# Final scale-and-shift of two layer norms moved from VectorE to ScalarE in a fused attention and mixture-of-experts block, with the order of work planned anew

### What does this kernel compute?

```python
def _layernorm(x, axis=-1, eps=1e-05):
    m = jnp.mean(x, axis=axis, keepdims=True)
    v = jnp.var(x, axis=axis, keepdims=True)
    return (x - m) / jnp.sqrt(v + eps)

# x: (8, 512, 128) f32; 16 heads of 8; 8 experts (128 -> 256 -> 128), the best 2 for each token, and one shared expert
x = _layernorm(x + attention(x, Wq, Wk, Wv, Wo))      # causal, with rotary positions
...
x = _layernorm(x + ffn(x))
# in ffn:
shared_out = jnp.einsum('tsh,shd->td', jax.nn.silu(sg) * su, sw2)
logits = xf @ router_w.T + experts_bias
rw, sel = jax.lax.top_k(logits, K)                    # K = 2, then softmax over the two
...
return (moe_out + shared_out).reshape(b, l, d)
```

### Which lines change?

The subtraction of the mean and the multiplication by the reciprocal deviation become one ScalarE activation per tile, `Identity(x * rstd + shift)`, with `shift = -mean * rstd` (128x4 numbers), which VectorE makes in one small instruction. ScalarE's activations carry the waits and the releases that VectorE's had, and VectorE's next statistics wait for them. COST prices the parts anew, and the numbers of AT and LATER are all replaced, so that the order is another one on every engine. The arithmetic on TensorE, the DMAs and their sizes are as before.

```diff
-AT = dict(routed0=0.11, routed1=-0.09, routed2=0.03, stay=0.1, values=2.52, v=8.37, rows1=-1.34, maxima1=1.39,
-          heads_T0=1.01, heads_T1=4.31, out_T=6.35, out=-38.83, ln1_stats=-3.2, ln1=5.7, x1_T=-16.93, router=8.19,
-          weights=3.57, load_residual=-23.7, load_x=-50.23, x_T=-54.28, project0=-51.68, project1=-52.47, rope=-52.45,
-          rest=-46.59, low=-40.26, store_parts=5.53, stack0=-57.52, stack1=-22.66, rows0=-13.29, maxima0=-7.97,
-          count=-21.0, rank=6.22, scatter=17.87, scatter_step=0.06, shared=12.74, shared_step=2.41, routed=32.73,
-          margin=1.5, apart=0.36, T=-2.05, tanh=2.03, glu=0.68, down=1.08, stored=4.0, weight_late=7.4, gather=6.73,
-          gather_step=2.44, combine=-1.3, lull_from=-11.19, lull_to=16.8, lull=1.63, routed_last_but_one=-0.76,
-          routed_last=-11.25, apart_last=2.76, gather_last=17.6, gather_step_last=0.08, combine_last=-35.06)
+AT = dict(routed0=-6.48, routed1=3.23, routed2=-3.64, stay=0.1, values=2.52, v=8.82, rows1=-10.18, maxima1=20.0,
+          heads_T0=1.98, heads_T1=4.31, out_T=5.02, out=-34.43, ln1_stats=0.03, ln1=3.68, x1_T=-35.32, router=2.11,
+          weights=16.39, load_residual=-26.49, load_x=-33.81, x_T=-42.72, project0=-48.39, project1=-43.25,
+          rope=-53.29, rest=-48.68, low=-42.6, store_parts=2.86, stack0=-57.61, stack1=-22.38, rows0=-10.65,
+          maxima0=3.64, count=-27.44, rank=15.56, scatter=24.31, scatter_step=0.14, shared=53.0, shared_step=4.4,
+          routed=39.36, margin=1.5, apart=0.04, T=-1.65, tanh=2.52, glu=-8.87, down=1.98, stored=0.31,
+          weight_late=12.21, gather=6.83, gather_step=2.44, combine=-1.24, lull_from=-10.3, lull_to=15.65, lull=1.63,
+          routed_last_but_one=-3.83, routed_last=-11.42, apart_last=3.58, gather_last=24.62, gather_step_last=0.03,
+          combine_last=-38.44)
...
-             low=(1160, 1280), heads_T=(803, 910), ln1_stats=(2120, 2260), ln1=(1030, 1140), router=(1955, 2060),
+             low=(1160, 1280), heads_T=(803, 910), ln1_stats=(2120, 2260), ln1=(70, 190), router=(1955, 2060),
...
+            def layernorm_end(src, sh, rs, dst, dst_sem):
+                for t in range(T):
+                    act.activation(dst[:, t, :], src[:, t, :], ACT.Identity, bias=sh[:, t:t + 1], scale=rs[:, t:t + 1])\
+                       .then_inc(dst_sem, 1)
+
+            def layernorm1_end(s):
+                act.wait_ge(shift1_done, s + 1)
+                if s >= X1RING:
+                    g = group_of[s - X1RING]
+                    act.wait_ge(scattered[g % 2], 16 * scatters_before(g))
+                    act.wait_ge(acc_done, T * (s - X1RING + 1))
+                layernorm_end(r1, shift, rstd, x1[:, s % X1RING, :, :], x1_sb)
+
+            def layernorm2_end(s):
+                act.wait_ge(shift2_done, s + 1)
+                if s > 0:
+                    act.wait_ge(out_done, s * 16)
+                layernorm_end(acc[:, s % ACCRING, :, :], shift2, rstd2, y_sb, y_sb_done)
...
-            def layernorm_end(n, src, m, rs, rstd_sem, dst, dst_sem):
+            def layernorm_shift(n, m, rs, rstd_sem, sh, shift_sem):
                 dve.wait_ge(rstd_sem, n + 1)
-                for t in range(T):
-                    dve.tensor_scalar(dst[:, t, :], src[:, t, :], m[:, t, 0:1], rs[:, t:t + 1],
-                                      ALU.subtract, ALU.mult).then_inc(dst_sem, 1)
+                dve.scalar_tensor_tensor(out=sh[:, :], in0=m[:, :, 0], scalar=-1.0, in1=rs[:, :], op0=ALU.mult, op1=ALU.mult)\
+                   .then_inc(shift_sem, 1)
 
             def layernorm1_stats(s):
+                if s > 0:
+                    dve.wait_ge(x1_sb, T * s)
                 dve.wait_ge(*filled("out", s, 0))
...
             def layernorm2_stats(s):
+                if s > 0:
+                    dve.wait_ge(y_sb_done, T * s)
                 layernorm_stats(s, acc[:, s % ACCRING, :, :], stats2, mv2, veps2, ln2_chain, var2)
```

More of the change, by code:

```diff
@@ L42 @@
[L42 to L57, removed]
@@ new lines @@
+LATER = {("act", "T"): -17.04, ("act", "down"): 5.58, ("act", "ln1"): 2.38, ("act", "out"): -19.92, ("act", "rest"):
+         5.03, ("act", "rope"): 3.07, ("act", "scores"): -1.52, ("act", "stack_first"): -0.68, ("act",
+         "tanh"): -0.49, ("act", "v"): -18.41, ("act", "values"): -68.26, ("act", "weights"): 16.7, ("act",
+         "x1_T"): 15.32, ("act", "x_T"): 26.75, ("dve", "combine"): 1.03, ("dve", "count"): -6.81, ("dve",
+         "glu"): -0.13, ("dve", "heads_T"): 6.94, ("dve", "ln1"): 4.44, ("dve", "ln1_stats"): -37.01, ("dve",
+         "ln2"): 10.43, ("dve", "ln2_stats"): -1.5, ("dve", "low"): -28.23, ("dve", "max"): 1.31, ("dve",
+         "max_rows"): -5.15, ("dve", "project"): 10.11, ("dve", "rank"): -7.26, ("dve", "rest"): 1.07, ("dve",
+         "rope"): -13.43, ("dve", "router"): -6.38, ("dve", "weights"): 22.74, ("pe", "count"): 14.8, ("pe",
[3 rows of a table added]
+         "values"): 4.55, ("pe", "x1_T"): -5.4, ("pe", "x_T"): 1.03, ("pool", "gather"): 4.55, ("pool",
+         "ln1"): -18.45, ("pool", "ln2"): 6.79, ("pool", "low"): -12.31, ("pool", "rest"): -17.84, ("pool",
+         "rope"): -3.76, ("pool", "scatter"): -0.63, ("pool", "scores"): -10.39, ("pool", "shared_rows"):
+         3.54, ("sp", "load_residual"): 18.2, ("sp", "load_rows"): 6.98, ("sp", "load_x"): 2.66, ("sp",
+         "maxima"): -20.86, ("sp", "out_rows"): 15.74, ("sp", "stack"): -6.7, ("sp", "store_parts"): 23.77,
+         ("sp", "store_rows"): 6.46, ("sp", "weight"): -29.29}
@@ L64 @@
     act=dict(x_T=(490, 620), rope=(960, 1080), rest=(960, 1080), stack_first=(635, 3200), v=(490, 620), values=(490, 620), out=(490, 620),
-             x1_T=(490, 620), weights=(110, 220), T=(160, 300), tanh=(275, 410), down=(173, 300), scores=(480, 620)),
+             x1_T=(490, 620), weights=(110, 220), T=(160, 300), tanh=(275, 410), down=(173, 300), ln1=(700, 840), ln2=(700, 840), scores=(480, 620)),
     dve=dict(project=(1200, 1310), max=(690, 800), max_rows=(1085, 1180), rope=(1160, 1250), rest=(1160, 1250),
-             low=(1160, 1280), heads_T=(803, 910), ln1_stats=(2120, 2260), ln1=(1030, 1140), router=(1955, 2060),
+             low=(1160, 1280), heads_T=(803, 910), ln1_stats=(2120, 2260), ln1=(70, 190), router=(1955, 2060),
              weights=(490, 600), count=(560, 660), rank=(1480, 1590), glu=(790, 900), combine=(2340, 2340),
-             ln2_stats=(1390, 1510), ln2=(1030, 1140)),
+             ln2_stats=(1390, 1510), ln2=(70, 190)),
     pool=dict(rope=(2310, 2380), rest=(2090, 2160), low=(2090, 2160), scores=(365, 440), scatter=(1010, 4700),
@@ L303, in needs @@
             if kind == "out":
-                return [("act", "out", s, 0), ("dve", "ln1", s - 1, 0), ("sp", "load_residual", s, 0)]
+                return [("act", "out", s, 0), ("act", "ln1", s - 1, 0), ("sp", "load_residual", s, 0)]
             if kind == "x1_T":
-                return [("dve", "ln1", s, 0)] + [("pe", "gate", step_of[("shared", s - 2, t)]) for t in range(T) if s >= 2]
+                return [("act", "ln1", s, 0)] + [("pe", "gate", step_of[("shared", s - 2, t)]) for t in range(T) if s >= 2]
             if kind == "router":
@@ L340, in needs @@
                 return [("dve", "router", s, 0)]
+            if kind == "ln1":
+                found = [("dve", "ln1", s, 0)]
+                if s >= X1RING:
+                    g = group_of[s - X1RING]
+                    found += [("pool", "scatter", g, *tile) for tile in tiles_in[g]]
+                    found += [("pool", "shared_rows", step_of[("shared", s - X1RING, t)]) for t in range(T)]
+                return found
+            if kind == "ln2":
+                return [("dve", "ln2", s), ("sp", "out_rows", s - 1)]
             if kind == "tanh":
@@ L354, in needs @@
             if kind == "ln1_stats":
-                return [("pe", "out", s, 0)]
+                return [("pe", "out", s, 0), ("act", "ln1", s - 1, 0)]
             if kind == "ln1":
[L357 to L362, removed]
+                return [("pool", "ln1", s, 0)]
             if kind == "weights":
@@ L370, in needs @@
             if kind == "ln2_stats":
-                return [("dve", "combine", s)]
+                return [("dve", "combine", s), ("act", "ln2", s - 1)]
             if kind == "ln2":
-                return [("pool", "ln2", s), ("sp", "out_rows", s - 1)]
+                return [("pool", "ln2", s)]
             return [("pe", kind, *key)]
@@ L387, in needs @@
             if kind == "shared_rows":
-                return [("act", "down", s), ("dve", "ln2", STEP[s][1] - ACCRING)]
+                return [("act", "down", s), ("act", "ln2", STEP[s][1] - ACCRING)]
             return [("dve", f"{kind}_stats", *key)]
@@ L415, in needs @@
             return found + [("pool", "gather", g - 2, *tile) for tile in tiles_in.get(g - 2, ())] if k == 0 else found
-        return [("dve", "ln2", s)]
+        return [("act", "ln2", s)]
     def length(part):
```

(16 more changed lines are left out.)

### Where does the old version spend its time?

The page is one execution under the profiler, slowest core; times in us unless marked ns, Lnnn a source line. Parts: engine busy times, 40 slices in busy tenths (PEclk is TensorE's granted clock), DMA queues, the critical chain, the costliest instruction groups (busy, mean ns, idle before and its releaser), DMA issues.

```text
span 647.4 us, 14906 instructions
## 1 busy us (share of the span) xinstructions
PE 532.2 (82%) x4373; PEld 360.1 (56%) x4373; DVE 472.5 (73%) x1961; ACT 320.3 (49%) x773; POOL 322.3 (50%) x530
## 2 busy tenths in 40 slices
PE   6657889899898999999888999998888984885540
PEld 3212344456453687756566766574567974784530
DVE  4497799989989858978868989998346763365342
ACT  3106666665676756466635565566653431342210
POOL 5405634733987513368635752566644436035523
PEclk9776799999899899899989899899799998698675
DMA  5980322131334386544457555523267874775631
GB/s 158 249 262 2 109 76 76 33 109 61 120 125 135 109 261 176 153 151 153 130 144 221 155 161 149 155 79 99 72 193 221 240 206 144 208 221 169 187 87 53
DMA packets 80063, 94.09 MB, mean 145 GB/s; under 512 B 10224, under 2 KB 61168, under 8 KB 79984
## 3 DMA queue, kind: packets, MB, share of 16 engines
q1 hardware_dynamic: 75600, 83.96, 44.3%
q0 software_dynamic: 4096, 8.40, 4.3%
q10 hardware_dynamic: 288, 0.79, 0.5%
HBM read 70.37 MB, written 22.35 MB: 143 GB/s over the span
## 4 chain that ended last, share of the span: by engine, by line
PE 55%; DVE 13%; issue 13%; ACT 5%; another core or an unknown queue 4%; DMA 3%; POOL 3%; SPq 2%; POOLq 0%; ACTq 0%; DVEq 0%
PE ps L1174 18%; PE ps L1080 10%; PE ps L1186 9%; PE ps L1036 8%; DVE sums L1256 5%; ACT probs L895 3%; PE ps L1158 2%; PE ps L1091 2%; PE ps L1022 1%; POOL yg L853 1%; DVE negmax L1256 1%; DVE gate L1381 1%; PE ps L1107 1%; DMA stack<-mparts 1%
## 5 line engine op out<-in xcount | busy, mean ns | idle before, releaser
L1256 DVE CUSTOM_DVE_ANT_0 sums<-ps,mask_sb 128x384 bf16<-128x384 f32 (+3 forms) x512 | 217.9, 483 | 33.9 <-PE ps L1036 32.2
L895 ACT ACTIVATE probs<-ps 128x512 f32<-128x512 f32 x320 | 171.1, 606 | 56.2 <-PE ps L1036 53.8
L831 POOL TENSOR_SCALAR_AFFINE_SELECT probs<-probs 128x256 f32<-128x256 f32 (+1 forms) x320 | 112.7, 364 | 156.2 <-ACT probs L895 150.2
L1036 PE MATMUL ps<-stack 64*128 64x512 bf16 (+3 forms) x1024 | 121.9, 316 | 22.2 <-DMA stack<-mparts 6.3
L1174 PE MATMUL ps<-xgT,w_tile 128*128 128x128 f32 x792 | 117.3, 299 | 18.3 <-issue 13.5
L1174 PEld LDWEIGHTS ps<-xgT,w_tile 128*128 128x128 f32 x792 | 106.4, 210 | 27.7 <-issue 22.7
L1381 DVE SCALAR_TENSOR_TENSOR gate<-th,ps 128x256 f32<-128x256 f32 x131 | 54.8, 418 | 83.0 <-ACT th L959 70.7
L959 ACT ACTIVATE th<-ps 128x256 f32<-128x256 f32 x131 | 50.4, 384 | 93.1 <-PE ps L1174 66.1
L1080 PE MATMUL ps<-probs,va 128*32 128x512 f32 (+3 forms) x1024 | 84.5, 473 | 5.4 <-POOL probs L831 3.5
L1036 PEld LDWEIGHTS ps<-stack 64*128 64x128 bf16 x1024 | 43.3, 96 | 79.3 <-issue 17.6
L1186 PE MATMUL ps<-w_tile,hid 128*128 128x128 f32 x396 | 67.6, 300 | 20.9 <-DVE hid L1389 17.6
(11 more groups left out here) (108 smaller groups left out, 602.5 us busy)
## 6 DMA issues: line engine op xcount, KB each, us to landing
w_tile<-in_experts SPq DMA_DIRECT2D x99, 384.0 KB
stack<-parts_scratch SPq DMA_DIRECT2D x106, 128.0 KB
rows_out<-y_routed SPq DMA_DIRECT2D x99, 64.0 KB
parts_scratch<-parts SPq DMA_DIRECT2D x16, 384.0 KB
xg<-rows_in SPq DMA_DIRECT2D x21, 256.0 KB
rows_in<-zeros SPq DMA_DIRECT2D x2, 1472.0 KB, 11.1
x_t<-in_x SPq DMA_DIRECT2D x8, 256.0 KB
x_r<-in_x SPq DMA_DIRECT2D x8, 256.0 KB
```

What stands on the lines that cost most here:

```text
L831: pool.affine_select(out=area, in_=area, compare_op=ALU.is_ge, fill=0.0, base=0, pattern=pattern, channel_multiplier=-1).then_inc(masked, 1)
L895: act.activation(probs[:, (s * NB + v) % PRING, :], bank("scores", s, v), ACT.Exp, scale=SCALE)\
L1036: return pe.matmul(into[:, at:at + width], here[:, stationary, at_s:at_s + P], here[:, moving, at_m:at_m + width], start=True, stop=True)
L1256: ins = dve.tensor_tensor_reduce(sums[:, use % 2, at:at + w], bank("max", s, u)[:, at:at + w], mask_sb[:, S - w:S], -1.0, 3.0e38, ALU.add, ...
```

### How fast was the old version?

| | |
|---|---|
| time, median of 3 runs | 652.41 us (647.12 to 653.58) |
| profiled execution, its own time | 649.31 us |
| span of the profiled execution | 647.4 us |
| busy: TensorE matmul, VectorE, ScalarE, GpSimd | 82%, 73%, 49%, 50% |
| the chain that ended last | TensorE 55%, VectorE 13%, issue 13%, ScalarE 5%, GpSimd 3%, DMA 3% |
| mean granted clock | 0.907 |

### Faster or slower?

New time over old: 1.0134, so slower.

| | before | after |
|---|---|---|
| time, median | 651.02 us (10 runs) | 656.76 us (10 runs) |
| ratio | 1 | 1.0134, 95% interval 1.0082 to 1.0186 |
| profiled execution, its own time | 649.31 us | 661.88 us |
| busy: matmul, VectorE, ScalarE, GpSimd | 82, 73, 49, 50% | 82, 69, 52, 49% |
| last copy of attention's values (ScalarE, `ot`) | 489.1 us | 484.2 us |

The change makes the kernel 1.3% slower, 8.7 us on 651.

What follows compares the result with a forecast made beforehand. It took nearly full TensorE, VectorE close behind, to bound the kernel up to about 500 us, then routed tiles leaving TensorE holes at a lowered clock. Sum: 652.4 - 2 - 5 + 0.3, about 646 us, range 635 to 658.

Steps and rivals of the forecast that it cites:

- the term of the new order: Whole kernel: the shared expert's place goes from 12.7 to 53 units behind its attention, gaining some 5 us.
- Eight tiles of the shared expert go from the full stretch into the holes behind attention.: From TensorE's nearly full time up to about 500 us into its idle gaps in the last 150 us: up to 12 us.
- A third to a half of it is gained.: Of the up to 12 us of shared-expert work moved into TensorE's late idle gaps, some 5 us is saved.
- VectorE's relief is worth about 2 us.: Normalizations: about 18 us leave VectorE, but TensorE is the fuller engine, so only about 2 us of time is gained.
- ScalarE gets at most 18 us, at 278 ns for an operation.: Normalizations' last step on ScalarE: at most 64 x 0.278 = 18 us, with room there, 30 of 50 us busy.
- The last set costs 0.3 us more.: Last four normalizations, on the path that sets the end: one more handoff and instruction cost about 0.3 us.
- The rival that was named: Last groups: shared work and ScalarE's activations push the chain from rows to gathers; about 660 us; slower by over 1%: 0.19.

### Why was the prediction wrong?

The forecast was 646 us, a gain of 1%, and the kernel became 1.3% slower. The measured 656.76 us lies inside the range, 635 to 658, near its upper end, but on the wrong side of the kernel before.

**The step that failed is the term of the new order,** put at 5 us gained. The new order alone, with the last step of the normalizations given back to VectorE, took 660.3 us, 1.5% more than the kernel before. The reason was not in the sum at all: the forecast read the new order only for one place, that of the shared expert, and priced nothing on GpSimd.

**The main cause: four indirect DMAs in a row.** The changed numbers of the planner left nothing between four of GpSimd's scatters of token rows, and they came back to back at 169 to 174 us. TensorE's products ended at 171.4 us, and ScalarE began to copy them only at 175.3 us, after the last scatter; TensorE stood still for 3.8 us and ran at half its rate behind it. With the 16 scatters of the first two sequences made ordinary DMAs of the same size, the changed kernel fell from 1.0134 to 0.997 of the kernel before, 10.7 us, and the kernel before, whose scatters are spread there, by 2.4 us (6.3 and 2.9 us by the medians of all runs). With this edit in both, the two kernels differ by 0.07%, with some 0.4% of uncertainty: most of the 8.7 us hangs on these scatters. The difference of the two gains, 8.3 us, is known to some 4 us only (an estimate from the intervals), so that it nearly equals 8.7 is chance. The traces agree: 6.6 us are won by the third sequence and kept to the end, while in the kernel before the same edit moves that point by 0.25 us. The three profiled executions with this stop are all of kernels more than 1% slower than the kernel before; where a change of the shared expert's place alone spread the scatters, the stop was gone and the time was that of the kernel before (0.998 and 0.999). The planner's rule that keeps indirect DMAs 2.6 us apart stood in the kernel and was a sign to look there.

**"Eight tiles of the shared expert go from the full stretch into the holes behind attention."** The premise was wrong: 8 of the 32 tiles lay there already in the kernel before (96 of 384 matmul records behind the last copy of attention's values), and 12 do in the changed one (144 records). So four were moved, not eight, and 5 routed tiles with them (50 instead of 45 are copied out there). These four carry 7.6 us of TensorE's busy time, not 12.

**"A third to a half of it is gained."** Nothing was. Attention did end earlier: with only the shared expert's place changed in the kernel before, by 10.6 us. Also that holes there take matmuls nearly free held: leaving out eight of twelve matmul records in each of the 12 tiles behind attention saved 0.3%, and in the 8 tiles of the kernel before 0.2%. The inference from the two failed. The stretch behind attention grew by 7.8 us all the same, and the total was 0.9992, a change that can't be told from none. A tile is more than its matmuls; its tanh, its products on VectorE, its copies and its place in five queues move too, and so do the routed tiles around it. Which of these lengthens the end was not measured and stays open.

**"VectorE's relief is worth about 2 us."** In the new order the two engines can't be told apart: 1.0134 with the last step on ScalarE, 1.0147 with it back on VectorE, so 2 us are neither shown nor refuted. In the old order, which was not planned for it, the move alone cost 1.4%: 659.3 us. The forecast had no term for that.

**"ScalarE gets at most 18 us, at 278 ns for an operation."** The 64 activations take 26.4 us, and ScalarE's total rose by 23.5 us. The price was that of a plain copy from PSUM; the activation with a scale and a shift per partition, from SBUF, takes 0.41 us in a row of four and 0.49 us alone. The Trainium skill, "ScalarE: Activation LUTs", section "Rules for kernel authors", budgets about 0.3 us for an activation with a pointer bias and 0.83 ns for an element; an estimate from that page for 128 elements is 0.41 us. The trace agrees for four in a row, and one alone takes 0.08 us more. More than its length counts where it stands. With the move alone in the old order, four of these activations ahead of exponentials made TensorE wait 1.62 us, and the projections behind this wait took 2.06 us instead of 1.10. That the whole cost of the move in the old order comes in this way was read from the trace, and no run took it away by itself.

**"The last set costs 0.3 us more."** It costs 0.65 us: 2.91 instead of 2.26 us from the power to the last tile, 0.53 of it because four activations take 1.65 us and four VectorE operations 1.12.

**The rival that was named,** 660 us because all the postponed work comes back in the chain behind attention, gave nearly the right time with the wrong cause, by luck. That stretch did become longer: 158 us before, and 170 us in the profiled execution of the new order with the shared matmuls thinned out. But postponement alone was neutral, and with the first group's scatters made ordinary the loss was gone although that stretch stayed at 646.0 - 476.3 = 170 us.

### What carries over to other kernels?

When a change comes with a new order, compare both orders engine by engine before pricing the operation that was moved, and look first where one engine now issues several indirect DMAs in a row while others wait for each other. A planner that keeps operations apart in its own time hands on only their order; if they have to stay apart on the chip, something must stand between them in the engine's line. Count also what lies behind a point before and after, and not only where a number in the plan says it should lie. Work that is taken from a full stretch and put into holes must be priced with all its engines and queue places; that the holes can take its matmuls says little. An operation that is moved to an engine with spare time still delays what stands behind it there, and a short stop of TensorE also costs clock.

### What did the runs show of the hardware?

GpSimd's indirect DMAs take about 0.96 us each, start 1.27 us apart when nothing stands between them, and hold up more than GpSimd. With four in a row, ScalarE's wait for matmuls that had ended at 171.4 us was let go at 175.3 us, about 1.4 us after the fourth had ended, and VectorE's wait for other matmuls at the same moment. The same was seen in three executions of this order (3.8, 3.9 and 3.8 us of standstill of TensorE). It is no matter of scatters alone: in the kernel before, under three gathers in a row, the copy of matmuls that had ended at 329.1 us began at 332.0 us, 1.1 us after the third.

```profile
326.73 2.36 PE L1080 MATMUL ps<-probs,va 128*32 128x512 f32 x32 [0.39 <-issue]
...
332.02 0.60 ACT L931 ACTIVATE ot<-ps 128x512 f32<-128x512 f32 x1 [5.05 <-remote]
...
327.49 0.96 POOL L853 DMA_INDIRECT yg<-rows_out,slot  x1 [0.16 <-issue]
328.75 0.95 POOL L853 DMA_INDIRECT yg<-rows_out,slot  x1 [0.30 <-issue]
330.00 0.96 POOL L853 DMA_INDIRECT yg<-rows_out,slot  x1 [0.30 <-issue]
```

Four ordinary DMAs from the same engine, of the same size and issued in one pack of 2.15 us, did not do this: the product ended 0.3 us after the pack, and the wait for it was let go within 0.2 us, 0.4 us after the pack's end and not 1.4. Whether ordinary ones hold anything up while they are being issued this place does not show. What in the indirect issue holds the others up no run shows either, and what the other rows of indirect DMAs cost, which both kernels have, was not measured.

A stop of TensorE costs more than its length. After the 3.8 us eight transposes took 1.97 us instead of 1.04. The rates are those of the two levels of 1.2 and 2.4 GHz. The mean granted clock from 165 to 180 us was 0.81 with the stop and 1.00 without it. The new order has slow stretches of another origin too: from 150 to 165 us the clock was 0.66 with and without the stop, against 1.00 in the kernel before. The Trainium skill, "TensorE: Matmul & The Clock Gate", section "Part 1: The HAM clock gate (the "warmup" mystery)", says that the clock is set by how busy the engine has been recently; the stop and the half rate behind it agree with that.
